# Two tile statistics in every head of the first cross attention, and four behind its last maxima

## The chip, the cores and the metric

The kernel runs on the eight cores of one Trainium2 chip. Each core computes its share of the output rows, and all eight run the same program. A core has five engines that run side by side and meet only at semaphores: TensorE (PE in the profile, PEld for its weight loads), VectorE (DVE), ScalarE (ACT), GpSimd (POOL) and SyncE (SP), which here starts nearly all transfers. The metric is the device time of one execution in microseconds, taken on the slowest core.

## The reference

The reference is a Perceiver with two blocks over x (2 x 256 x 256) and a context (2 x 4096 x 256). Only two parts of it matter here. The first cross attention has 16 heads of 16 channels:

```python
scores = jnp.einsum('bhqd,bhkd->bhqk', q, k) / jnp.sqrt(jnp.float32(D_K))
scores = jnp.where(m == 0, jnp.float32(NEG_INF), scores)
p_attn = jax.nn.softmax(scores, axis=-1)
x = jnp.einsum('bhqk,bhkd->bhqd', p_attn, v)
```

The second cross attention, later, reads the same context through a layer norm, so it needs mean and variance of each of the 4096 context rows:

```python
m = jnp.mean(x, axis=-1, keepdims=True)
v = jnp.mean(jnp.square(x - m), axis=-1, keepdims=True)
return (x - m) * jax.lax.rsqrt(v + EPS) * g + b
```

Between the two stands a linear recurrence (the scan) whose matrix powers depend on weights alone.

## The kernel before, in words

The program is written by hand, engine by engine. What stands in an engine's block is issued in just that order, and each wait holds up everything behind it on the same engine. No scheduler moves anything.

**The heads.** The first cross attention goes head by head, h = 0 to 15. For a head, the maxima of the scores come first, one head ahead of the exponents: TensorE computes eight blocks of 128 x 1024 scores (`maximum_scores`, L1457) into two wide banks in turn, and VectorE takes the masked row maximum of each (`maxima`, L2141, which the trace shows as a custom instruction of 1.2 us and a short read of its accumulator). TensorE may fill a bank again only when VectorE has taken it (`a_max_taken`). After the eighth block VectorE reduces, and splits the maximum in two (L2151, L2154, L2157); TensorE turns the result (L1467) and ScalarE copies it (L1062) into the queries, on which the exponents of that head wait. The exponents (L1483, L1490 on TensorE, L1076 on ScalarE) and the weighted sums (L1507) of head h are interleaved on TensorE with the maxima of head h + 1, so the engines go in step.

**What rides on the heads.** Two pieces of other work lie between the maxima on VectorE:
- the statistics of the context rows. The context is cut into 8 tiles of four times 128 rows, 32 pieces (e, t). `tile_stat` (L2125) is one BN_STATS on 128 x 256. `STATS` lists all 32 in order; `maxima` takes a slice of it from head `STAT_FROM` = 2 on, and issues one piece behind each of the first maxima of the head. The 32 aggregates (`tile_aggregate`, L2129) come behind the last head.
- one slice of a matrix power of the scan (`power_slice`: L2067, a product of 128 x 512 with both inputs in SBUF, and L2071, its reduction) behind the fourth maximum (`SLICE_AT` = 3) of heads 1 to 14. Head 15 has none.

GpSimd computes other products of the scan during the same heads. In each head it waits for TensorE's weighted sums, copies that head's values (L842), and goes on with a product of 128 x 512 (L867), folds (L859), a product of 128 x 1024 (L876) and folds again.

**SyncE's queue.** The context tiles lie in four places. Tiles 0 to 3 are loaded ahead of the heads, tiles 4 to 7 at heads 8, 10, 12 and 14 when the old tile's statistics are taken (`tile_load`, L672). When all 32 statistics are there, tiles 0 to 3 are loaded again, to be normalised (`sp.wait_ge(tile_st, TILES * 4)`), and behind them SyncE issues six small loads for the scan and the experts, the first of them `WgT`.

**Behind the heads.** VectorE runs the aggregates, two slices (L2067, L2071), then `post_dve` (L624 to L635), which waits for sums that TensorE makes in the last head (L590), two more slices and the reciprocal and shift of the tiles (L2171, L2173). ScalarE takes the square root (L1095) behind its last exponents and normalises tile 0 (L1121) when the shift is ready.

Of the kernel before, what the change touches and what calls it, by code (L numbers as in the profile page):

```python
# [44 lines left out]
H = 16  # L45
# [30 lines left out]
EXP_RING = 3  # L76
ROWS_SCALE = 2048.0
ROWS_LIMIT = 60000.0
STAT_FROM = 2
TILE_LOADS = (8, 10, 12, 14)  # L80

NKC = (S2 + S) // P
# [73 lines left out]
def program(nc, a, out):  # L156

    with ExitStack() as ctx:
# [66 lines left out]
        def part(k, g):  # L225
            return parts[k // 2 % PLACES][:, g, :, k % 2 * 256:k % 2 * 256 + 256]
# [262 lines left out]
        def step_terms(place, c=None):  # L489
            first, _, v = STEP_PLACES[place]  # L490
            v = v.rearrange("p (c m a n) -> p c m a n", m=DC, a=NST, n=NST + 1)
            return v if c is None else v[:, c - first, :, :, :]
# [128 lines left out]
        def post_dve(dve, j):  # L621
            dve.wait_ge(pa_sum, 2 * j + 1)
            if j == 0:
                dve.tensor_scalar(all_masked, DEN[0][:, 0:S], 0.5, None, ALU.is_lt).then_inc(pa_rec, 1)  # L624
                dve.wait_ge(pa_rec, 1)
            dve.scalar_tensor_tensor(out=safe_den[:, j, :], in0=all_masked, scalar=float(S2), in1=DEN[j][:, 0:S],
                                     op0=ALU.mult, op1=ALU.add).then_inc(pa_rec, 1)
            dve.wait_ge(pa_rec, 2 * j + 2)
            dve.reciprocal(recA[:, j, :], safe_den[:, j, :]).then_inc(pa_rec, 1)
            dve.wait_ge(pa_oc, j + 1)  # L630
            dve.scalar_tensor_tensor(out=OC[:, j, :], in0=all_masked, scalar=sumv[:, j:j + 1], in1=OC[:, j, :],
                                     op0=ALU.mult, op1=ALU.add).then_inc(pa_on, 1)
            dve.wait_ge(pa_rec, 2 * j + 3)
            dve.wait_ge(pa_on, 2 * j + 1)
            dve.tensor_tensor(ON[:, j, :], OC[:, j, :], recA[:, j, :], ALU.mult).then_inc(pa_on, 1)  # L635
# [370 lines left out]
        def _(act):  # L1006
# [141 lines left out]
            def sums_taken(i):  # L1148
                m, lo, hi = SUMMED[i]
                act.wait_ge(gate_mm, DC + i + 1)  # L1150
                sums = sums_bank(i).rearrange("p (c n) -> p c n", n=NST)
                if lo == 0:
                    act.activation(ST[:, m, 0, 0, :], sums[:, 0, :], ACT.Copy).then_inc(turned_weights, 1)
                for place, (first, final, _) in enumerate(STEP_PLACES):
                    c0, c1 = max(lo, first), min(hi, final + 1)
                    if c0 < c1:
                        act.activation(step_terms(place)[:, c0 - first:c1 - first, m, :, NST], sums[:, c0 - lo:c1 - lo, :], ACT.Copy)\
                            .then_inc(turned_weights, 1)
# [880 lines left out]
        def _(dve):  # L2039
# [21 lines left out]
            def power_slice(q):  # L2061

                power, r_ = q // 8, q % 8
                x = kP[:, power % 2 * 2, :, :]
                if q:
                    dve.wait_ge(powers, 2 * q)
                dve.tensor_tensor(power_terms, x[:, 2 * r_:2 * r_ + 2, :].unsqueeze(2).broadcast_to([P, 2, NST, NST]),  # L2067
                                  x.rearrange("p k m -> p m k").unsqueeze(1).broadcast_to([P, 2, NST, NST]), ALU.mult)\
                    .then_inc(powers, 1)
                dve.wait_ge(powers, 2 * q + 1)  # L2070
                dve.tensor_reduce(kP[:, (1 - power % 2) * 2, 2 * r_:2 * r_ + 2, :], power_terms, AX.X, ALU.add)\  # L2071
                    .then_inc(powers, 1)
# [23 lines left out]
            def half_piece(i, j):  # L2096
                dve.wait_ge(mask_in[i], 16)
                src = maskw[i].rearrange("p (j y x r) -> p j y x r", j=2, y=2, x=2)
                dst = maskb[:, i // 2, i % 2 * 2048:(i % 2 + 1) * 2048].rearrange("p (j x y r) -> p j y x r", j=2, y=2, x=2)
                ins = dve.tensor_scalar(dst[:, j], src[:, j], 0.0, OFF, ALU.is_equal, ALU.mult)  # L2100
                if j:
                    ins.then_inc(mask_ready, 1)

            for b in range(B):

                for k in range(NPK):
                    dve.wait_ge(kp_h, k + 1)
                    dve.scalar_tensor_tensor(out=part(k, 1), in0=RB[k % 4].rearrange("p (x r) -> p x r", x=2),
                                             scalar=cols[:, C_BK + k // 8:C_BK + k // 8 + 1], in1=part(k, 0),
                                             op0=ALU.add, op1=ALU.subtract).then_inc(kp_l, 1)  # L2110
                    if k in HALF_PIECE_AT:
                        half_piece(*HALF_PIECE_AT[k])
                dve.wait_ge(x_sums, 2 + 8)
                dve.tensor_reduce(xsum, xpart, AX.X, ALU.add).then_inc(x_sums, 1)
                for j in range(2):
                    half_piece(3, j)
                dve.wait_ge(sv_mm, 1)
                dve.tensor_copy(sumv, OP[:, 0:DC]).then_inc(x_sums, 1)
                for q in range(KEY_SLICES, VALUE_SLICES):
                    power_slice(q)  # L2120
                dve.wait_ge(kp_d[0], KEYS_STORED)

                def tile_stat(e, t):
                    dve.wait_ge(stat_in[e % 4], (e // 4 + 1) * 16)
                    dve.bn_stats(cstats[:, e, t, :], ctile[:, e % 4, t, :]).then_inc(tile_st, 1)  # L2125

                def tile_aggregate(e, t):
                    dve.wait_ge(tile_st, e * 4 + t + 1)
                    dve.bn_aggr(cmv[:, e * 4 + t, :], cstats[:, e, t, :]).then_inc(tile_ag, 1)  # L2129


                STATS = [(e, t) for e in range(TILES) for t in range(4)]

                def maxima(h):
                    g = b * H + h
                    h0 = h - STAT_FROM
                    stats_ = STATS[h0 * len(STATS) // (H - STAT_FROM):(h0 + 1) * len(STATS) // (H - STAT_FROM)] if h0 >= 0 else []
                    for i in range(MAX_STEPS):
                        t, c = divmod(i, 4)
                        dve.wait_ge(a_max_mm, g * MAX_STEPS + i + 1)  # L2140
                        dve.tensor_tensor_reduce(unread[i % 2], [WIDE0, WIDE1][i % 2][:, :], maskb[:, t, c * 1024:(c + 1) * 1024],  # L2141
                                                 1.0, NEG, ALU.add, ALU.max, mpart[:, t, c:c + 1])\
                            .then_inc(a_max_taken, 1)
                        if i < len(stats_):
                            tile_stat(*stats_[i])
                        for q in FIRST_HEAD_SLICES.get(i, ()) if h == 0 else ():
                            power_slice(q)
                        if 1 <= h <= HEAD_SLICES and i == SLICE_AT:
                            power_slice(13 + h)
                    dve.wait_ge(a_max_taken, (g + 1) * MAX_STEPS + 2)  # L2150
                    dve.tensor_reduce(nm[:, :], mpart[:, :, :], AX.X, ALU.max, negate=True).then_inc(a_split, 1)  # L2151
                    dve.wait_ge(a_split, g * 3 + 1)
                    dve.wait_ge(a_turned, g + ONE)
                    dve.scalar_tensor_tensor(out=msplit[:, :, 0], in0=nm[:, :], scalar=1 / ROWS_SCALE, in1=limits,  # L2154
                                             op0=ALU.mult, op1=ALU.min).then_inc(a_split, 1)
                    dve.wait_ge(a_split, g * 3 + 2)
                    dve.scalar_tensor_tensor(out=msplit[:, :, 1], in0=msplit[:, :, 0], scalar=-ROWS_SCALE, in1=nm[:, :],  # L2157
                                             op0=ALU.mult, op1=ALU.add).then_inc(a_split, 1)

                dve.wait_ge(consts, 5)  # L2160
                for h in range(H):
                    maxima(h)
                for e, t in STATS:
                    tile_aggregate(e, t)
                for q in range(SLICES - LAST_SLICES, SLICES - 2):
                    power_slice(q)
                post_dve(dve, 0)
                for q in range(SLICES - 2, SLICES):
                    power_slice(q)
# [156 lines left out]
            for n in range(NT * 4):  # L2326
                t, e2 = n // 4, n % 4
# [108 lines left out]
            for p in range(1, PAIRS):  # L2436
                units_taken(p)
                maxima(p)
# [174 lines left out]
```

## Time and profile before

| | |
|---|---|
| median of the two timed runs | 853.76 us (853.30 to 854.23) |
| the profiled execution, its own time | 839.17 us |
| span of its slowest core (core 4) | 837.4 us; the others 831.5 to 834.9 |
| first cross attention's maxima, core 4 | from 60 to 290 us |
| busy in the span | PE 777.1, DVE 618.9, ACT 527.6, POOL 493.3 us |

The profiled execution took 14.59 us less than the median of the timed runs. A row of the timeline gives start, duration, engine, line, operation and tiles; in brackets stands how long the engine sat idle ahead of it, and what released it. `score_bank`, `turn_bank` and `proj_bank` are PSUM; RS, RK, RV, RX, WA, PT, QR and OA are buffers in SBUF.

### The profile page before, as it was taken

Reading aid. Unit: us, or ns where it says so; the run is one execution under the profiler, and the core shown is the slowest. Engines: PE = TensorE matmul, PEld = TensorE weight load, DVE = VectorE, ACT = ScalarE, POOL = GpSimd, SP = SyncE. Lnnn points to the kernel's source line nnn. Section 1 sums busy time; section 2 is a strip of 40 time slices with the busy share of each in tenths; the row PEclk is TensorE's granted clock in tenths of the full one; section 3 lists DMA queues with packets and bytes.
Section 4 is the critical chain, followed back from the end, with each engine's and each line's share of the span. In section 5 each row is a group of like instructions: output and inputs, shape, how many; then the busy total and the mean of one; then the engine's idle time right before and its main releaser. Section 6 shows DMA issues by size and latency. Waiting matters only on the chain.

```text
span 837.4 us, 20272 instructions; the slowest of 8 cores (831.5 to 837.4 us)
## 1 busy us (share of the span) xinstructions
PE 777.1 (93%) x8459; PEld 502.3 (60%) x8492; DVE 618.9 (74%) x982; ACT 527.6 (63%) x886; POOL 493.3 (59%) x404
## 2 busy tenths in 40 slices
PE   5998899999999988979889999999999999989988
PEld 2486232232222238955759696878777786958666
DVE  4589999999999878857376777777777777675342
ACT  2661677676767778774478676867676767752222
POOL 3897586767676845940029584858677684941000
PEclk9999999999999999999999999999999999999989
DMA  8962311121210402287000000000000000520000
GB/s 239 338 178 71 109 38 40 54 55 39 67 52 23 128 14 90 77 293 234 2 20 3 20 2 20 2 21 2 21 2 22 2 3 1 176 101 2 2 1 9
DMA packets 31410, 53.83 MB, mean 64 GB/s; under 512 B 3613, under 2 KB 24271, under 8 KB 30288
## 3 DMA queue, kind: packets, MB, share of 16 engines
q1 hardware_dynamic: 31318, 52.53, 20.4%
q8 instruction: 67, 1.10, 0.6%
q14 instruction: 25, 0.20, 0.1%
HBM read 43.44 MB, written 9.08 MB: 63 GB/s over the span
## 4 chain that ended last, share of the span: by engine, by line
PE 71%; DVE 18%; DMA 5%; issue 3%; ACT 2%; SPq 1%; POOL 0%; DVEq 0%; ACTq 0%; POOLq 0%
PE score_bank L1714 8%; PE turn_bank L1777 7%; PE proj_bank L1507 7%; PE score_bank L1719 6%; DVE WA L2370 6%; PE proj_bank L1719 4%; PE turn_bank L1483 4%; PE score_bank L1457 3%; PE score_bank L1765 3%; PE turn_bank L1490 3%; PE proj_bank L1714 2%; DVE RK L2141 2%; DVE RS L2067 2%; PE proj_bank L1483 2%; DMA RX<-ctxT_dram 2%
## 5 line engine op out<-in xcount | busy, mean ns | idle before, releaser
L985 POOL TENSOR_TENSOR RV<-RV,RS 128x960 f32<-128x960 f32 x72 | 154.8, 2150 | 8.9 <-POOL RV L985 0.4
L976 POOL TENSOR_TENSOR RS<-RS 128x960 f32<-128x960 f32 (+1 forms) x31 | 57.9, 1878 | 124.4 <-ACT RS L1224 124.4
L859 POOL TENSOR_TENSOR RK<-RK 128x256 f32<-128x256 f32 (+1 forms) x141 | 98.1, 695 | 11.1
L1232 ACT ACTIVATE RS<-RS 128x960 f32<-128x960 f32 x96 | 90.3, 958 | 9.8 <-DVE RS L2346 8.1
L2141 DVE CUSTOM_DVE_ANT_0 RK<-score_bank,RS 128x1024 bf16<-128x1024 f32 x64 | 78.2, 1222 | 14.6 <-PE score_bank L1457 14.2
L1276 ACT ACTIVATE RS<-score_bank 128x960 f32<-128x960 f32 x64 | 62.2, 971 | 40.7 <-DVE WA L2370 24.8
L2141 DVE CUSTOM_DVE_ANT_0 OA<-score_bank,RS 128x1024 bf16<-128x1024 f32 x64 | 77.8, 1216 | 2.0 <-PE score_bank L1457 2.0
L2346 DVE TENSOR_TENSOR RS<-RS,turn_bank 128x960 f32<-128x960 f32 x65 | 73.2, 1145 | 3.9 <-ACT RS L1224 3.9
L1714 PE MATMUL score_bank<-RX,RS 128*128 128x512 f16 x288 | 66.1, 379 | 6.6 <-ACT RS L1276 6.3
L1076 ACT ACTIVATE RK<-turn_bank 128x512 f32<-128x512 f32 x104 | 59.6, 593 | 14.6 <-PE proj_bank L1490 7.1
L2370 DVE TENSOR_TENSOR WA<-score_bank,WA 128x960 f32<-128x960 f32 x48 | 55.5, 1156 | 9.3 <-PE score_bank L1765 6.0
L1507 PE MATMUL proj_bank<-RK,RS 128*32 128x256 f32 x640 | 60.7, 391 | 0.0
L2353 DVE SCALAR_TENSOR_TENSOR RK<-score_bank,RK 128x512 f16<-128x512 f32 (+1 forms) x56 | 37.1, 675 | 27.5 <-ACT RK L1239 27.5
L1719 PE MATMUL score_bank<-RS,RX 128*128 128x128 f16 x960 | 56.2, 219 | 0.0
L1457 PE MATMUL score_bank<-RS,PT 64*128 64x512 f16 x256 | 48.9, 379 | 7.2 <-DVE mpart L2141 6.1
L1719 PEld LDWEIGHTS score_bank<-RS,RX 128*128 128x128 f16 x960 | 54.4, 98 | 0.0
L1765 PE MATMUL score_bank<-RK 64*128 64x160 f16 x1152 | 49.2, 233 | 5.2 <-ACT RS L1276 5.0
L1483 PE MATMUL turn_bank<-RK,QR 128*128 128x512 bf16 x144 | 50.2, 383 | 3.5 <-issue 3.2
L1076 ACT ACTIVATE PT<-turn_bank 128x512 f32<-128x512 f32 x62 | 35.9, 595 | 27.0 <-PE proj_bank L1490 15.1
L1714 PEld LDWEIGHTS score_bank<-RX,RS 128*128 128x128 f16 x288 | 27.4, 98 | 39.2 <-issue 7.9
L1490 PE MATMUL turn_bank<-PT,RS 64*128 64x256 f16 x332 | 48.3, 274 | 0.0
L1765 PEld LDWEIGHTS score_bank<-RK 64*128 64x128 f16 x1152 | 40.0, 95 | 13.8 <-ACT RS L1276 10.6
(411 smaller groups left out, 1779.5 us busy)
## 6 DMA issues: line engine op xcount, KB each, us to landing
RX<-ctx_dram SPq DMA_DIRECT2D x16, 512.0 KB, 6.8
RX<-ctxT_dram SPq DMA_DIRECT2D x4, 1024.0 KB, 13.8
RS<-key_parts SPq DMA_DIRECT2D x32, 128.0 KB
RX<-context_normed SPq DMA_DIRECT2D x8, 512.0 KB, 6.3
RS<-mask_dram SPq DMA_DIRECT2D x3, 1024.0 KB, 18.8
RK<-pairW_dram SPq DMA_DIRECT2D x7, 384.0 KB, 3.4
RS<-key_parts SPq DMA_DIRECT2D x32, 64.0 KB
RV<-ew_dram SPq DMA_DIRECT2D x1, 2048.0 KB
```

What stands on the lines that cost most here:

```text
L859: tap(lambda: pool.tensor_tensor(dst, lo, hi, ALU.add))
L985: pool.tensor_tensor(run, step(0) if s_ == 1 else run, step(s_), ALU.add).then_inc(c_acc, 1)
L1076: act.activation(expS[n % 8], exp_bank(h, n), ACT.Exp).then_inc(a_exp, 1)
L1232: act.activation(step(s_), step(s_), ACT.Exp, scale=SCL).then_inc(c_exp, 1)
L1457: mm = pe.matmul([WIDE0, WIDE1][i % 2][:, x * 512:(x + 1) * 512], qryS[rows_, u, t * P:(t + 1) * P], keyS[rows_, u, c * 512:(c + 1) * 512] ...
L1483: pe.matmul(exp_bank(h, m), identb, maskT[:, 2 * m:2 * m + 2, :].rearrange("p k q -> p (k q)"), start=True, stop=False, skip_group_check=True)
L1507: mm = pe.matmul(OT[32 * c:32 * c + 32, 0:S], VH[:, v, k, :], expS[k // 2 % 8][:, k % 2 * S:(k % 2 + 1) * S], start=k < 4, stop=k >= 28, s ...
L1714: mm = pe.matmul(bank[:, lo:hi], w, x, start=st, stop=sp_)
L1719: mm = pe.matmul(bank[:, kk * P:(kk + 1) * P], x, w, start=st, stop=sp_)
L1765: mm = pe.matmul(step_bank(s_)[:, u, i * NQ:(i + 1) * NQ], keyP[head, gk, k * P:(k + 1) * P], keyP[head, gq, S2 + S:S2 + S + NQ], start=(n ...
L2141: dve.tensor_tensor_reduce(unread[i % 2], [WIDE0, WIDE1][i % 2][:, :], maskb[:, t, c * 1024:(c + 1) * 1024], 1.0, NEG, ALU.add, ALU.max, m ...
L2370: dve.tensor_tensor(run, step_bank(s_), run, ALU.max).then_inc(c_run, 1)
```

## The change

`maxima` took as many statistics as an even division of 32 over 14 heads gives: two in ten heads, three in heads 5, 8, 12 and 15. Now every head from 2 to 15 takes two, 28 in all, and the four that are left are issued behind head 15, ahead of the aggregates. The same 32 statistics are taken in the same order.

```diff
-STAT_FROM = 2
+STAT_FROM, HEAD_STATS = 2, 2
...
-                    stats_ = STATS[h0 * len(STATS) // (H - STAT_FROM):(h0 + 1) * len(STATS) // (H - STAT_FROM)] if h0 >= 0 else []
+                    stats_ = STATS[h0 * HEAD_STATS:(h0 + 1) * HEAD_STATS] if h0 >= 0 else []
...
                 for h in range(H):
                     maxima(h)
+                for e, t in STATS[(H - STAT_FROM) * HEAD_STATS:]:
+                    tile_stat(e, t)
                 for e, t in STATS:
                     tile_aggregate(e, t)
```

The other engines' instructions stay as they are. VectorE in head 5, from the second statistic to the slice, before (a row with `ISA OA` or `ISA RK` is one maximum, `ISA mpart` its accumulator's read):

```order
L2125 BN_STATS RS<-RX 128x6 [waits stat_tile_in_1]
L2141 ISA OA,mpart<-score_bank,RS 128x1024 [waits a_max_mm]
L2141 ISA mpart 128x1
L2125 BN_STATS RS<-RX 128x6 [waits stat_tile_in_2]
L2141 ISA RK,mpart<-score_bank,RS 128x1024 [waits a_max_mm]
L2141 ISA mpart 128x1
L2067 TENSOR_TENSOR RS<-RS 128x512 [waits scan_powers]
```

and now:

```order
L2125 BN_STATS RS<-RX 128x6 [waits stat_tile_in_1]
L2141 ISA OA,mpart<-score_bank,RS 128x1024 [waits a_max_mm]
L2141 ISA mpart 128x1
L2141 ISA RK,mpart<-score_bank,RS 128x1024 [waits a_max_mm]
L2141 ISA mpart 128x1
L2067 TENSOR_TENSOR RS<-RS 128x512 [waits scan_powers]
```

One BN_STATS less stands ahead of the slice; heads 8 and 12 change in the same way, and head 15, which has no slice, loses its third too.

VectorE behind the last maxima, before:

```order
L2157 SCALAR_TENSOR_TENSOR QR<-QR,nm 128x2 [waits a_split]
L2129 BN_AGGR RS<-RS 128x2 [waits tile_stat] x32
L2067 TENSOR_TENSOR RS<-RS 128x512 [waits scan_powers]
L2071 TENSOR_REDUCE RS<-RS 128x32 [waits scan_powers]
L2067 TENSOR_TENSOR RS<-RS 128x512 [waits scan_powers]
L2071 TENSOR_REDUCE RS<-RS 128x32 [waits scan_powers]
L624 TENSOR_SCALAR RS<-score_bank 128x256 [waits post_summed]
```

and now:

```order
L2157 SCALAR_TENSOR_TENSOR QR<-QR,nm 128x2 [waits a_split]
L2125 BN_STATS RS<-RX 128x6 [waits stat_tile_in_3] x4
L2129 BN_AGGR RS<-RS 128x2 [waits tile_stat] x32
L2067 TENSOR_TENSOR RS<-RS 128x512 [waits scan_powers]
L2071 TENSOR_REDUCE RS<-RS 128x32 [waits scan_powers]
L2067 TENSOR_TENSOR RS<-RS 128x512 [waits scan_powers]
L2071 TENSOR_REDUCE RS<-RS 128x32 [waits scan_powers]
L624 TENSOR_SCALAR RS<-score_bank 128x256 [waits post_summed]
```

Four BN_STATS, those of tile 7, stand between the split of the last maxima and the aggregates; SyncE's second load of tiles 0 to 3 waits for the last of them.

## Rows read from the trace of the kernel before

**Rows 1.** Timeline of VectorE: first reduction behind each head's eighth maximum (L2151).
```profile
124.80 0.16 DVE L2151 TENSOR_REDUCE nm<-mpart 128x2 f32<-128x10 f32 x1
...
138.19 0.16 DVE L2151 TENSOR_REDUCE nm<-mpart 128x2 f32<-128x10 f32 x1
...
152.41 0.16 DVE L2151 TENSOR_REDUCE nm<-mpart 128x2 f32<-128x10 f32 x1
...
166.10 0.17 DVE L2151 TENSOR_REDUCE nm<-mpart 128x2 f32<-128x10 f32 x1
...
275.50 0.16 DVE L2151 TENSOR_REDUCE nm<-mpart 128x2 f32<-128x10 f32 x1
...
288.89 0.16 DVE L2151 TENSOR_REDUCE nm<-mpart 128x2 f32<-128x10 f32 x1
```
**Rows 2.** Timelines of VectorE and GpSimd: slice and product, head 4, then 5.
```profile
131.49 1.03 DVE L2067 TENSOR_TENSOR RS<-RS 128x512 f32<-128x512 f32 x1
...
131.53 2.13 POOL L867 TENSOR_TENSOR RK<-scan_transition,WA 128x512 f32<-128x512 f32 x1
...
143.63 0.42 DVE L2125 BATCH_NORM_STATS2 RS<-RX 128x6 f32<-128x256 f32 x1
...
144.93 1.28 POOL L867 TENSOR_TENSOR RK<-scan_transition,WA 128x512 f32<-128x512 f32 x1
...
145.10 1.99 DVE L2067 TENSOR_TENSOR RS<-RS 128x512 f32<-128x512 f32 x1
```
**Rows 3.** Timeline, heads 4 and 5: idle of VectorE, of GpSimd, and of TensorE.
```profile
136.93 1.23 DVE L2141 CUSTOM_DVE_ANT_0 RK<-score_bank,RS 128x1024 bf16<-128x1024 f32 x1 [0.26 <-PE score_bank L1457]
...
144.36 0.61 POOL L842 COPY RS<-RV 128x512 f32<-128x512 f32 x1 [2.77 <-PE proj_bank L1507]
...
149.00 0.39 PE L1457 MATMUL score_bank<-RS,PT 64*128 64x512 f16 x2 [0.59 <-DVE mpart L2141]
```
**Rows 4.** Timeline of VectorE in head 15: third statistic, and two later maxima.
```profile
280.93 0.42 DVE L2125 BATCH_NORM_STATS2 RS<-RX 128x6 f32<-128x256 f32 x1
...
282.69 1.23 DVE L2141 CUSTOM_DVE_ANT_0 OA<-score_bank,RS 128x1024 bf16<-128x1024 f32 x1 [0.20 <-PE score_bank L1457]
...
287.62 1.23 DVE L2141 CUSTOM_DVE_ANT_0 RK<-score_bank,RS 128x1024 bf16<-128x1024 f32 x1 [0.41 <-PE score_bank L1457]
```
**Rows 5.** Timeline of VectorE behind the last maxima.
```profile
289.93 2.21 DVE L2129 BATCH_NORM_AGGREGATE RS<-RS 128x2 f32<-128x6 f32 x32
292.06 1.64 DVE L2067 TENSOR_TENSOR RS<-RS 128x512 f32<-128x512 f32 x1
...
294.46 1.27 DVE L2067 TENSOR_TENSOR RS<-RS 128x512 f32<-128x512 f32 x1
...
299.40 0.42 DVE L624 TENSOR_SCALAR RS<-score_bank 128x256 f32<-128x256 f32 x1 [2.95 <-PE score_bank L590]
...
315.12 0.75 DVE L2043 BATCH_NORM_STATS2 stats<-X 128x6 f32<-128x256 f32 x2
```
**Rows 6.** Timelines of SyncE's queue and ScalarE: second load of the tiles, and users.
```profile
281.38 2.71 SPq L672 DMA_DIRECT2D RX<-ctx_dram  x4
284.20 0.88 SPq L657 DMA_DIRECT2D RV<-WgT_dram  x1
...
302.15 0.33 SPq L657 DMA_DIRECT2D scan_transition<-window_dram  x1
...
305.63 1.28 ACT L1095 ACT_TABLE_LOAD   x1
...
308.22 2.08 ACT L1121 ACTIVATE RX<-RX,RS 128x256 f32<-128x256 f32 x4
...
321.59 0.47 ACT L1145 ACTIVATE RV<-proj_bank,cols 128x256 f32<-128x256 f32 x1
```
**Rows 7.** The page's list of DMA issues (KB, us to landing), and line L672's landings.
```profile
RX<-ctxT_dram SPq DMA_DIRECT2D x4, 1024.0 KB, 13.8
...
DMA to landing us min/median/max: 3.8/6.8/9.0
```

## The prediction

> **What bounds the kernel now.** I read the chain of waits through the first cross attention first: through most heads it runs over TensorE, but through heads 5, 8 and 12 it stays on VectorE for the whole head. So the question is what those heads cost. The timeline of VectorE answers it. The reduction behind the eighth maximum comes once a head [rows 1]. Between heads 3 and 4, both with two statistics, the starts are 124.80 and 138.19, a period of 13.39 us. Head 5, with three, ends at 152.41, a period of 14.22, and head 6, which has two again, at 166.10, a period of 13.69. The excess is 0.83 + 0.30 = 1.13 us.
>
> A BN_STATS takes 0.42 us [rows 2], and behind one the next instruction starts about 0.33 us later (the two of the layer norm take 0.75 together, of which the second is 0.42 [rows 5]). So one more of them can't by itself be 1.13 us. The rest is in the slice. In head 4 VectorE's product starts at 131.49 and GpSimd's at 131.53: VectorE's takes 1.03 us and GpSimd's is stretched to 2.13. In head 5 the third statistic at 143.63 puts VectorE's product behind GpSimd's, at 145.10 against 144.93, and now it is VectorE's that is stretched, to 1.99, while GpSimd's takes 1.28 [rows 2]. Whichever of the two starts second waits for the other: VectorE loses 0.96 us by coming second, GpSimd 0.85.
>
> The head has little room for that. In a head with two statistics VectorE has 0.26 us of idle left behind the slice [rows 3]. In head 5 it is TensorE that waits 0.59 us ahead of its next block of scores, for VectorE to free the bank [rows 3], and the exponents queued behind that block wait too.
>
> The Trainium skill says the same of the mechanism and adds the condition ("SBUF — State Buffer", "Who interferes with whom"): a VectorE instruction with two SBUF inputs and a GpSimd instruction that reads SBUF exclude each other, and issue order decides who blocks. BN_STATS has one such input, and by that rule a statistic costs nothing but its place in the order. Where the product of the slice is the whole loss, the sum by the rule is 3 x 0.96 = 2.9 us, an estimate from the stretched product; by the period it is 3.4, below, and I go by the period.
>
> **The change, step by step.**
>
> 1. Heads 5, 8 and 12 lose their third statistic. Each becomes what the ten heads with two are, so each gives back 1.13 us: 3 x 1.13 = 3.4 us. The check is one subtraction over all three: from 138.19 to 275.50 are ten heads [rows 1], 137.31 us; at 13.39 each they are 133.90, and the difference is 3.41. TensorE, ScalarE and GpSimd go in step with this, and each head's exponents wait for the maxima, so the whole stage comes forward by that. The bounds: if only the statistic's own 0.33 us came back, it would be 1.0 us; more than 3.4 can't come back, since a head of two statistics is the best there is to compare with. I take 3.4, because the place it comes from is the whole period and not an operation.
>
> 2. Head 15 loses its third statistic too, at no gain. It has no slice, and its period, from 275.50 to 288.89 [rows 1], is 13.39 with three. Just behind the third statistic VectorE is idle again for 0.20 us, and for 0.41 before its last maximum [rows 4]: TensorE, with its exponents, sets that pace.
>
> 3. Four BN_STATS are added behind the last maxima. At 0.33 us each they move the aggregates by 4 x 0.33 = 1.3 us, and with them the two slices. TensorE has its split of the maxima already, so nobody in the heads waits. What waits is `post_dve`, and it had 2.95 us of idle ahead of it, until TensorE's sums of the last head [rows 5]. So 2.95 - 1.3 = 1.6 us of idle are left and the cost is nothing. If that cover went, each further microsecond would be paid in full, since from 299.40 on VectorE has hardly an idle moment until the tiles' shift. The nearest eater is the slices: their products take 1.64 and 1.27 us there [rows 5], against 1.99 for the worst case [rows 2]. Both at 1.99 adds 0.35 + 0.72 = 1.07, and 1.3 + 1.07 = 2.4 is still under 2.95. The lower bound is nothing, the upper, if GpSimd's folds stretched both by a further 0.96, is 1.3 + 1.07 + 1.92 - 2.95 = 1.3 us. I take nothing.
>
> 4. The aggregates are ready for ScalarE 1.3 us nearer to its square root, which starts at 305.63 [rows 6] behind its exponents; the aggregates were done at 292.06, so 13 us of cover go down to some 12.
>
> 5. The second load of tiles 0 to 3 is held to the last statistic, which moves from head 15's third (280.93 + 0.42 = 281.35 [rows 4], issue at 281.38 [rows 6]) to behind the last maxima: 289.93 - 3.4 + 1.4 = 287.9 us in the new kernel's time. The four issues take 2.7 us and the longest such load landed 9.0 us after its issue [rows 7], so the last tile is there at 299.6. ScalarE normalises tile 0 at 308.22 - 3.4 = 304.8 [rows 6]. Cover of 5 us, cost nothing. The six small loads behind them move from 284.20 to about 290.7 and end by 295; the first user of WgT's product is ScalarE at 321.59 - 3.4 [rows 6]. The load of the window, at 302.15, waits for GpSimd and finds the queue empty as before.
>
> 6. The tiles' order and places are the same, and a tile is loaded at heads 8 to 14 with its old tile's statistics long taken: tile 3's last one moves from head 8 to head 9, some 30 us ahead of the load at head 14 that asks for it. The later statistics come later than before, never ahead of their tile.
>
> The sum is -3.4 + 0 + 0 = -3.4 us, on the profiled execution 839.17 - 3.4 = 835.8. Everything behind this attention hangs on its result, so nothing later takes the 3.4 us back. The timed runs' median stands 14.59 us above the profiled execution, which the change does nothing about; on it the forecast is 853.76 - 3.4 = **850.4 us**.
>
> **The rivals.**
>
> A. *The order of the two products tips in every head* (slower). VectorE's slice is ahead of GpSimd's product by 0.04 us in a head of two statistics [rows 2]. Anything that delays VectorE by 0.05 us more decides it, and the price is that of head 5: 1.13 us in each of thirteen heads with two statistics and a slice, 14.7 us in place of 3.4 now, so +11.3 and 865.1 us. Against it: in the trace the ten two-statistic heads all keep the order on all eight cores, also in heads 2, 3 and 4, which follow one another without a head of three between them, and the heads are now alike from head 2 on. For it is only how thin the lead is. The skill's sentence that issue order decides speaks for the price, not for the tipping.
>
> B. *Only the statistic's time returns*: GpSimd comes second now and loses 0.85 us in three more heads, and might become late itself. Then 1.0 us, 852.8. Against it: it waits for TensorE for 2.8 us ahead of its copy in a head [rows 3], so it has three times what it loses.
>
> C. *The tail gives part back*: the four statistics and stretched slices pass the 2.95 us, 1.3 us as worked out, or the loads come late. The slowest 1 MB transfer row is 13.8 us [rows 7]; at twice that, for 2 MB, the tiles would land at 315.5 and ScalarE would be 10.7 us late, +7.3 in the end. Against the second: in this stretch four such loads never took over 9.0 us. The first leaves -2.1 us, 851.7; the second would give 861.1.
>
> D. *The runs stand at another level.* The same program took 839.17 once and 853.76 twice. If the changed kernel is timed at the lower of these, the forecast reads 835.8 with the mechanism unchanged.
>
> **How the numbers follow.** The mechanism as forecast has 0.82, A 0.04, B 0.06, C 0.08. For the level I put 0.75 on that of the timed runs, 0.25 on D, whatever the mechanism. About 2% is what a measurement of this kernel can tell from no change, 17 us; none of A to C passes it (A is +1.3%), and D would only if the two kernels were timed at unlike levels. So faster 0.04, same 0.94, slower 0.02. The likeliest case's own range is 848.5 to 852.5: 850.4 with the spread of the two runs, 0.9 us, and the 1.3 us of the tail on either side. It holds less than 8 in 10 once D is counted, so the range goes down to 834.5 to take in D; upward it ends at 853.5, which holds B and most of C and leaves out A.
>
> **What would show it.** In the changed kernel's trace: periods of 13.39 us from head 2 to head 15 without an exception; all of VectorE's slices in these heads at 1.03 us and none at 1.99; GpSimd's product at 2.13 in heads 5, 8 and 12 too; VectorE's chain no longer whole in any head; idle of some 1.6 us ahead of `post_dve`, and `post_dve` 3.4 us earlier; the tiles' second load issued at about 288 and no wait of ScalarE ahead of its first normalising. Slices at 1.99 in every head would mean A, periods over 13.39 with slices at 1.03 would mean B, no idle ahead of `post_dve` or a wait on a tile C.

## The result: 3.0 us less, at the level of the profiled execution

| | before | changed |
|---|---|---|
| median of the executions timed side by side | 839.49 us (13) | 836.20 us (14) |
| lowest | 838.08 us | 835.00 us |
| ratio, 95% interval | | 0.9964 (0.9953 to 0.9975) |
| span of the slowest core, profiled | 837.4 us (core 4) | 833.6 us (core 1) |

0.0036 of 839.49 is 3.0 us, with an interval of 2.1 to 3.9; 3.4 had been forecast. Executions of one program fall at several levels by the clock that TensorE is granted (most of the changed kernel's at 835 to 836.5 or at 851 to 853 us), and the ratio above compares only those at full clock. The two timed runs shown before the prediction took 853.3 and 854.23; of the next eleven of the same kernel eight took 838 to 840. So the change in time came as forecast and the predicted time, 850.4, stands 14 us too high.

The page of the changed kernel: its first line, and the chain that ended last by engine.

```profile
span 833.6 us, 20305 instructions; the slowest of 8 cores (827.4 to 833.6 us)
...
PE 75%; DVE 12%; DMA 6%; issue 2%; ACT 2%; SPq 1%; POOL 1%; DVEq 0%; ACTq 0%
```

VectorE's share of the chain was 18% in the kernel before and is 12% now: the three whole heads that stood on it are gone. The first reduction behind the eighth maximum, in the timeline of VectorE on core 1 of the changed kernel (heads 3 to 6, then 14 and 15), answer [rows 1]:

```profile
124.90 0.16 DVE L2151 TENSOR_REDUCE nm<-mpart 128x2 f32<-128x10 f32 x1
...
138.29 0.16 DVE L2151 TENSOR_REDUCE nm<-mpart 128x2 f32<-128x10 f32 x1
...
151.69 0.16 DVE L2151 TENSOR_REDUCE nm<-mpart 128x2 f32<-128x10 f32 x1
...
165.08 0.17 DVE L2151 TENSOR_REDUCE nm<-mpart 128x2 f32<-128x10 f32 x1
...
272.23 0.16 DVE L2151 TENSOR_REDUCE nm<-mpart 128x2 f32<-128x10 f32 x1
...
285.62 0.16 DVE L2151 TENSOR_REDUCE nm<-mpart 128x2 f32<-128x10 f32 x1
```

Head 5 takes 151.69 - 138.29 = 13.40 us where it took 14.22, head 6 takes 13.39 where it took 13.69, and from 138.29 to 272.23 are 133.94 us where they were 137.31. That is 3.37 us, and every period from head 3 on is 13.39 or 13.40 on all eight cores. The slice and GpSimd's product in head 5, from the timelines, and all thirteen slices of the heads in one row (count: shortest/median/longest in ns), answer [rows 2]:

```profile
144.98 1.03 DVE L2067 TENSOR_TENSOR RS<-RS 128x512 f32<-128x512 f32 x1
...
145.03 2.13 POOL L867 TENSOR_TENSOR RK<-scan_transition,WA 128x512 f32<-128x512 f32 x1
...
L2067 DVE TENSOR_TENSOR RS<-RS x13: 1027/1032/1033, 104.8 to 265.5; 128x512 f32<-128x512 f32 x13
```

VectorE is first by 0.05 us, as in a head of two before. None of the thirteen is long now; in the kernel before the longest was 2000 ns.

Behind the last maxima, VectorE's timeline, then GpSimd's copies and SyncE's loads, answer [rows 5, 6]:

```profile
286.64 1.40 DVE L2125 BATCH_NORM_STATS2 RS<-RX 128x6 f32<-128x256 f32 x4
287.95 2.20 DVE L2129 BATCH_NORM_AGGREGATE RS<-RS 128x2 f32<-128x6 f32 x32
290.07 1.12 DVE L2067 TENSOR_TENSOR RS<-RS 128x512 f32<-128x512 f32 x1
...
291.95 1.04 DVE L2067 TENSOR_TENSOR RS<-RS 128x512 f32<-128x512 f32 x1
...
296.11 0.42 DVE L624 TENSOR_SCALAR RS<-score_bank 128x256 f32<-128x256 f32 x1 [2.40 <-PE score_bank L590]
...
299.76 0.86 DVE L631 SCALAR_TENSOR_TENSOR RS<-RS,QR 128x256 f32<-128x256 f32 x1 [0.99 <-ACT RS L618]
...
299.13 1.21 POOL L940 COPY RS<-WA 128x256 f32<-128x256 f32 x2
...
288.06 2.63 SPq L672 DMA_DIRECT2D RX<-ctx_dram  x4
290.81 0.68 SPq L657 DMA_DIRECT2D RV<-WgT_dram  x1
```

The four statistics cost 1.3 us of VectorE, as said. The idle ahead of the post-processing is 2.40 us and not 1.6, because the two slices, a little later now, meet GpSimd differently and take 1.12 and 1.04 us in place of 1.64 and 1.27. The second load of the tiles is issued at 288.06, where 287.9 was forecast, and lands before anybody asks. What was not forecast is the instruction at 299.76 (L631, both inputs in SBUF): it takes 0.86 us, where it took 0.68 at the same place in the kernel before. GpSimd's copies and L631 in the kernel before:

```profile
302.25 1.20 POOL L940 COPY RS<-WA 128x256 f32<-128x256 f32 x2
...
303.06 0.68 DVE L631 SCALAR_TENSOR_TENSOR RS<-RS,QR 128x256 f32<-128x256 f32 x1 [0.99 <-ACT RS L618]
```

GpSimd lost more against the two slices, arrives 0.2 us later at its copies (0.63 us ahead of L631, where it was 0.81), and L631 ends in both kernels 0.3 us behind the end of those copies. So about 0.2 us of the 3.4 is given back.

Three stretches make it possible to compare the kernels below by their traces: from head 1's reduction to head 15's (A), from there to the first instruction of the post-processing, L624 (B), and on to the layer norm's first statistics, L2043 (C). They are differences of starts in VectorE's timeline, on one core of each kernel whose TensorE ran at full clock there. Between such cores of one kernel each stretch differs by 0.1 us or less in most kernels, A by up to 0.2 in three of them.

| kernel | A, us | B, us | C, us |
|---|---|---|---|
| before | 190.82 | 10.51 | 15.72 |
| changed | 187.51 | 10.49 | 15.91 |
| third statistic behind the slice | 187.51 | 10.48 | 15.69 |
| GpSimd held back | 188.00 | 10.51 | 15.71 |
| statistics one maximum later | 201.90 | 10.49 | 15.93 |
| one and three by turns | 194.13 | 10.49 | 15.92 |
| tail alone | 190.81 | 10.50 | 15.77 |
| slice into the last head | 187.44 | 10.00 | 15.64 |
| the same, reciprocal later | 187.50 | 10.02 | 15.64 |

### The profile page after: what moved, and what is told of

Its sections match the earlier page's. It is cut to its first block, busy times and chain, and to the rows that moved or that the text cites. A ratio compares the mean times of both kernels' runs of the same rounds, so it can differ in the third digit from the quotient of the medians.

```text
span 833.6 us, 20305 instructions; the slowest of 8 cores (827.4 to 833.6 us)
## 1 busy us (share of the span) xinstructions
PE 784.2 (94%) x8492; PEld 501.9 (60%) x8492; DVE 616.9 (74%) x982; ACT 527.7 (63%) x886; POOL 493.4 (59%) x404
## 4 chain that ended last, share of the span: by engine, by line
PE 75%; DVE 12%; DMA 6%; issue 2%; ACT 2%; SPq 1%; POOL 1%; DVEq 0%; ACTq 0%
PE proj_bank L1507 8%; PE score_bank L1714 8%; PE turn_bank L1777 7%; PE score_bank L1719 6%; DVE WA L2372 6%; PE turn_bank L1483 5%; PE proj_bank L1719 5%; PE score_bank L1457 3%; PE turn_bank L1490 3%; PE score_bank L1765 3%; PE proj_bank L1483 3%; PE proj_bank L1714 2%; DMA context_normed<-RS 2%; DMA RX<-ctxT_dram 2%; PE proj_bank L1490 2%
## 5 line engine op out<-in xcount | busy, mean ns | idle before, releaser
L859 POOL TENSOR_TENSOR RK<-RK 128x256 f32<-128x256 f32 (+1 forms) x141 | 95.1, 675 | 11.1
L1483 PE MATMUL turn_bank<-RK,QR 128*128 128x512 bf16 x166 | 57.2, 386 | 0.1
```

The costliest lines, as they stand in the source:

```text
L859: tap(lambda: pool.tensor_tensor(dst, lo, hi, ALU.add))
L1483: pe.matmul(exp_bank(h, m), identb, maskT[:, 2 * m:2 * m + 2, :].rearrange("p k q -> p (k q)"), start=True, stop=False, skip_group_check=True)
```

## The experiments

Two theories stood against each other. Order: a third statistic costs a head 1.13 us because it puts VectorE's product behind GpSimd's. Work: it costs that because VectorE has too much to do in the head.

**Third statistic behind the slice.** The kernel before, with the third statistic of heads 5, 8, 12 issued after the slice (head 15's at the same place, without a slice).

```diff
-                        if i < len(stats_):
+                        if i < min(2, len(stats_)):
                             tile_stat(*stats_[i])
...
                         if 1 <= h <= HEAD_SLICES and i == SLICE_AT:
                             power_slice(13 + h)
+                            for e, t in stats_[2:]:
+                                tile_stat(e, t)
...
```

> The kernel before with all its counts, three statistics in heads 5, 8, 12 and 15, but the third stands behind the slice and not ahead of it. VectorE does the same work in each head. If the price of a third statistic is that it puts VectorE's product behind GpSimd's (theory O, order), the product stays first at 1.03 us; the statistic's 0.33 us meet the 0.26 us of idle that a head has left behind its slice, so a head costs at most 0.1 us in place of 1.13, and the kernel is 3.1 to 3.4 us faster than before, some 836.3 where before is at 839.5. If the price is the amount of work of VectorE in the head (rival W), the three heads keep periods of 14.22 and 13.69 us and the time is that of before.

Measured: ratio 0.9972 (0.9950 to 0.9994) to before, 2.3 us with an interval of 0.5 to 4.2, wide enough for the 3.4 expected. VectorE's timeline of head 5 (core 7):

```profile
144.34 1.03 DVE L2067 TENSOR_TENSOR RS<-RS 128x512 f32<-128x512 f32 x1
145.41 0.69 DVE L2071 TENSOR_REDUCE RS<-RS 128x32 f32<-128x512 f32 x1
146.01 0.42 DVE L2125 BATCH_NORM_STATS2 RS<-RX 128x6 f32<-128x256 f32 x1
...
151.04 0.17 DVE L2156 TENSOR_REDUCE nm<-mpart 128x2 f32<-128x10 f32 x1
```

The product is first and short, the statistic follows, and A is 187.44 to 187.51 us on the eight cores, just that of the changed kernel, with three statistics in each of the three heads. The heads' whole gain is had without taking a single statistic out of a head. Work has fallen.

**GpSimd held back.** VectorE's program is that of before; GpSimd clears its product's buffer first in heads 5, 8 and 12 and waits for the end of the clearing.

```diff
+HELD = (5, 8, 12)
...
+                    if h + 1 in HELD:
+                        pool.wait_ge(taps, made[0] + ONE)
+                        pool.memset(kTv, 0.0).then_inc(held, 1)
+                        pool.wait_ge(held, HELD.index(h + 1) + 1)
                     vector(*vectors.pop(0))
```

> The kernel before, VectorE's program untouched. GpSimd alone does one more thing: in the heads in which VectorE takes three statistics and a slice (5, 8, 12) it clears the buffer of its product (128 x 512) just before it writes the product there, some 0.5 us, which puts the product behind VectorE's slice. GpSimd waits 2.8 us for TensorE in each head, so this costs it nothing. Theory O: VectorE's product takes 1.03 us in those three heads as in the others, the third statistic is nearly free, and the time is 3.1 to 3.4 us under before. Rival W: VectorE has as much to do as before, so nothing changes. If clearing itself excludes VectorE, its cost shows as a longer maximum or statistic at that place.

Measured: ratio 0.9985 (0.9963 to 1.0008), which alone would say little. The trace says it (core 5, head 5: the third statistic, then VectorE's product, GpSimd's clearing and its product of 128 x 512, its product of 128 x 1024, and VectorE's split of the maxima; lines are those of this kernel, six or two further down):

```profile
142.24 0.42 DVE L2131 BATCH_NORM_STATS2 RS<-RX 128x6 f32<-128x256 f32 x1
...
143.71 1.04 DVE L2073 TENSOR_TENSOR RS<-RS 128x512 f32<-128x512 f32 x1
...
143.52 0.53 POOL L905 MEMSET RK<- 128x512 f32 x1
144.12 1.77 POOL L869 TENSOR_TENSOR RK<-scan_transition,WA 128x512 f32<-128x512 f32 x1
...
147.99 2.83 POOL L878 TENSOR_TENSOR RK<-RS 128x1024 f32<-128x1024 f32 x1
...
150.40 0.44 DVE L2160 SCALAR_TENSOR_TENSOR QR<-nm,QR 128x2 f16<-128x2 f32 x1
```

With the same instructions on VectorE in the same order, three statistics ahead of the slice, its product takes 1.04 us and A is 188.00: 2.8 of the 3.3 us come back by moving GpSimd alone. The clearing overlaps the product for 0.34 us and does not hold it up. What stays is 0.17 us a head (13.56 - 13.39, in the period behind each head of three). L2160, the first product of the split, accounts for it in size: it takes 0.44 us, against 0.22 in a head of two, and in both it ends with GpSimd's product of 128 x 1024. The same two rows for head 5 of the changed kernel:

```profile
149.26 2.82 POOL L876 TENSOR_TENSOR RK<-RS 128x1024 f32<-128x1024 f32 x1
...
151.89 0.22 DVE L2154 SCALAR_TENSOR_TENSOR QR<-nm,QR 128x2 f16<-128x2 f32 x1
```

That product ends at 147.99 + 2.83 = 150.82 with GpSimd held back and the split at 150.84; here it is 152.08 and 152.11, but the split starts only 0.19 us ahead of that end and not 0.42. That this is all of the rest was not tried apart. In the kernel before, the split behind a head of three takes still longer: there it starts beside GpSimd's fold that follows, which ends at 153.16 us, the split at 153.18. Head 4, a head of two, then head 5:

```profile
138.39 0.22 DVE L2154 SCALAR_TENSOR_TENSOR QR<-nm,QR 128x2 f16<-128x2 f32 x1
...
152.61 0.57 DVE L2154 SCALAR_TENSOR_TENSOR QR<-nm,QR 128x2 f16<-128x2 f32 x1
```

So the lost turn costs VectorE 0.96 us in the product and then 0.35 in the split. With the statistic's 0.33 that is 1.64 us, of which the head's idle takes up some 0.5, and 1.13 is left.

**Statistics one maximum later.** The changed kernel with both statistics one place down.

```diff
-                        if i < len(stats_):
-                            tile_stat(*stats_[i])
+                        if 1 <= i <= len(stats_):
+                            tile_stat(*stats_[i - 1])
```

> The changed kernel, two statistics in each head and four behind the last, but behind the second and third maximum and not the first and second. VectorE's work in each head is the same. The first statistic no longer falls into the 0.7 us that VectorE waits for its second block, so the slice starts about 0.2 us later, against a lead of 0.04 us. Theory O: in all thirteen heads with a slice the product comes second, 1.99 us, and each head pays what head 5 paid, 1.13 us: 13 x 1.13 = 14.7 us over the changed kernel, 11.3 over the kernel before. Rival W, by which only the number of statistics counts: the time of the changed kernel, 3 us under before.

Measured: 849.04 us in its one execution at full clock on all cores, 11.3 us over the median of such executions of before beside it (837.7), as expected; with one execution there is no interval. Heads 4 and 5 on core 4, VectorE's and GpSimd's timelines:

```profile
131.09 1.99 DVE L2067 TENSOR_TENSOR RS<-RS 128x512 f32<-128x512 f32 x1
...
145.59 1.98 DVE L2067 TENSOR_TENSOR RS<-RS 128x512 f32<-128x512 f32 x1
...
145.41 1.27 POOL L867 TENSOR_TENSOR RK<-scan_transition,WA 128x512 f32<-128x512 f32 x1
```

All thirteen products are long, heads 3 to 14 take 14.49 to 14.54 us, and A is 14.4 us over the changed kernel's (14.7 expected) with two statistics in every head, the same number as there. This is rival A of the prediction made to happen: the same two statistics, one maximum later, turn the order in every head.

**One and three by turns.** The changed kernel with one line different.

```diff
-                    stats_ = STATS[h0 * HEAD_STATS:(h0 + 1) * HEAD_STATS] if h0 >= 0 else []
+                    stats_ = STATS[h0 * HEAD_STATS - h0 % 2:(h0 + 1) * HEAD_STATS - (h0 + 1) % 2] if h0 >= 0 else []
```

> The changed kernel with one and three statistics by turns in heads 2 to 15, 28 in all as there, and four behind the last maxima. Six heads with a slice (3, 5, 7, 9, 11, 13) have three. The mean work of a head is that of the changed kernel. Theory O: a head with three tips the order and pays 1.13 us whatever its neighbours, so 6 x 1.13 = 6.8 us over the changed kernel and 3.4 over the kernel before. A rival, that a lighter head ahead makes up for a heavier one: nothing, the time of the changed kernel. In between if part of it is made up.

Measured: ratio 1.0052 (1.0030 to 1.0075), 4.4 us over before, where 3.4 was expected; A is 6.6 us over the changed kernel's (6.8 expected), and periods go 14.22 and 13.68 by turns. The price of a head with three is that of its own order; a light neighbour gives nothing back.

**Tail alone.** Before, with head 15's third statistic moved behind the last maxima.

```diff
+                    if h == H - 1:
+                        stats_ = stats_[0:2]
...
+                tile_stat(*STATS[-1])
                 for e, t in STATS:
                     tile_aggregate(e, t)
```

> The kernel before with three statistics in heads 5, 8 and 12 as they were, but head 15 takes two and the last statistic of all stands behind the last maxima. Only the tail's half of the change, with one statistic in place of four. Theory: head 15's third costs nothing, since TensorE paces that head, so periods stay 13.39, 14.22 and 13.69; behind the last maxima the 2.95 us of idle ahead of the post-processing take up the 0.33 us. The time is that of before, within 0.3 us. Rival, that head 15's third statistic was worth something: up to 1.1 us faster.

Measured: ratio 1.0003 (0.9989 to 1.0018), on another chip, where before takes 888.63 us. Nothing, as expected. This run showed more. On its core 2, and on five others, TensorE was granted 0.81 to 0.82 of its clock in heads 2 to 5 (windows: stretch, length, busy time and count of each engine, then PEclk, DMA share and GB/s), and head 5, with three statistics, looked like this:

```profile
104.00:136.00 32.00, 31.22 (x268) 8.74 (x270) 25.65 (x50) 19.43 (x38) 17.98 (x19) 0.81 0.11 30
136.00:182.00 46.00, 44.83 (x388) 12.47 (x390) 37.49 (x68) 29.15 (x57) 28.58 (x33) 0.82 0.15 43
...
159.17 1.06 DVE L2067 TENSOR_TENSOR RS<-RS 128x512 f32<-128x512 f32 x1
...
159.31 2.06 POOL L867 TENSOR_TENSOR RK<-scan_transition,WA 128x512 f32<-128x512 f32 x1
```

There TensorE paces every head at 15.67 us, head 5 too (151.34 to 167.00); VectorE has time for the third statistic and keeps the lead, 0.14 us. So in these traces a third statistic costs 1.13 us only in heads that TensorE runs at full clock. Heads 8 and 12 of the same core, at full clock, take 14.22 and 14.23 us.

**Six in the last head.** The changed kernel with the last four statistics in head 15.

```diff
-                    stats_ = STATS[h0 * HEAD_STATS:(h0 + 1) * HEAD_STATS] if h0 >= 0 else []
+                    stats_ = STATS[h0 * HEAD_STATS:(h0 + 1) * HEAD_STATS if h < H - 1 else len(STATS)] if h0 >= 0 else []
...
-                for e, t in STATS[(H - STAT_FROM) * HEAD_STATS:]:
-                    tile_stat(e, t)
```

> The changed kernel with the four left-over statistics in head 15, behind its third to sixth maximum, and none behind the last. Head 15 has no slice and VectorE is idle for about 0.4 us ahead of each of its later maxima, so four times 0.33 us should fit: period 13.4 to 13.6. The tail behind the last maxima is that of before, so the stretch from the first instruction of the post-processing to the layer norm should be 15.7 us again and not the 15.9 that it is in the changed kernel. In all 0.2 us less than the changed kernel to 0.2 more. If statistics cost TensorE whatever stands beside them (rival), head 15 grows by 0.3 us for each, 1.3 in all.

Measured: 886.4 us at its median beside 888.63, with no interval. In the trace head 15 takes 13.39 or 13.40 us on all cores with six statistics in it, B is 10.5 and C 15.7, that of before. So a statistic is free in this head, where no slice's order is at stake, and the 0.2 us of the tail belong to the four behind the last maxima.

**A slice into the last head**, on top of the first experiment.

```diff
-HEAD_SLICES = 14
+HEAD_SLICES = 15
...
-                for q in range(SLICES - LAST_SLICES, SLICES - 2):
+                for q in range(SLICES - LAST_SLICES, SLICES - 1):
                     power_slice(q)
                 post_dve(dve, 0)
-                for q in range(SLICES - 2, SLICES):
+                for q in range(SLICES - 1, SLICES):
```

> The kernel of the first experiment (third statistic behind the slice), and the slices of the matrix powers moved up by one: head 15 takes one too, and only one slice instead of two stands between the post-processing of the first eight heads and the tiles' reciprocal. Head 15's VectorE work grows by 1.75 us to some 13.2 us, just under its period of 13.39. If VectorE bounds the stretch behind the post-processing, up to 1.75 us come back; but the reciprocal behind the slice waits for ScalarE's square root, done 0.5 us before VectorE comes to it now, so about 0.5 us is expected, 835.8 where before is at 839.5. If head 15 becomes VectorE-bound, some of it is lost there.

and **the reciprocal later**: the four lines of L2171 and L2173 moved behind L2186.

> The same, and the reciprocal and shift of the tiles, which wait for ScalarE's square root, stand behind the addition of the biases and the product of the taps instead of ahead of them. VectorE then has 1.4 us of other work while ScalarE takes the root, so the whole 1.75 us of the slice should come back: 3.4 + 1.7 = 5.1 us under before, some 834.4 where before is at 839.5. If only the 0.5 us of the run without this reordering comes, something else than VectorE bounds that stretch.

Measured: ratios 0.9954 (0.9930 to 0.9977) and 0.9958 (0.9939 to 0.9978). Neither stretch C shortens by more than 0.08 us: with a slice less in it, VectorE waits for others, and the slice that is left takes 1.46 us beside GpSimd's copies (L940). Its timeline in the first of the two, then in the second (both core 3):

```profile
321.60 0.35 DVE L2173 RECIPROCAL RS<-RS 128x32 f32<-128x32 f32 x1 [0.99 <-ACT RS L1095]
```

```profile
320.60 0.75 DVE L641 TENSOR_TENSOR X<-X,score_bank 128x256 f32<-128x256 f32 x2 [0.58 <-PE score_bank L601]
```

First it is ScalarE's root, and with that out of the way TensorE's biases; the 1.75 us expected of the second run were not VectorE's to give, and that expectation failed. The first run was expected to gain 0.5 us, in C too. It gained them, but at another place, B: 10.0 in place of 10.5. Its number was right by luck. Head 15 now has a slice, VectorE's product is ahead of GpSimd's, and GpSimd's folds no longer meet the split of the last maxima. That instruction in the kernel before, and in this one:

```profile
289.09 0.73 DVE L2154 SCALAR_TENSOR_TENSOR QR<-nm,QR 128x2 f16<-128x2 f32 x1
```

```profile
304.00 0.22 DVE L2156 SCALAR_TENSOR_TENSOR QR<-nm,QR 128x2 f16<-128x2 f32 x1
```

**The changed kernel and its two followers once more**, side by side.

> The changed kernel itself, beside the two that follow, on one chip with them. 3.0 to 3.4 us under before where TensorE runs the heads at full clock in most executions (ratio 0.9960 to 0.9965).

> The kernel of the first experiment again. Its heads are as short as those of the changed kernel and its tail is that of before, 0.2 us shorter, so 3.4 us under before, and not to be told from the changed kernel by time.

> The kernel with the third statistic behind the slice and a slice in head 15 too. By its trace from the first look, head 15's split of the maxima is no longer held up by GpSimd and the stretch to the post-processing is 0.5 us shorter: 3.4 + 0.5 = 3.9 us under before, ratio 0.9953, and 0.7 us under the changed kernel, at the edge of what can be told.

Measured on a third chip, where before takes 860.74 us at its median: medians 857.13, 856.58 and 855.35; ratios 0.9968 (0.9901 to 1.0035), 0.9937 (0.9896 to 0.9977) and 0.9888 (0.9770 to 1.0007). The order of the three is as expected, the intervals overlap, and by time none of them can be called better than another. By their traces the third is some 0.75 us shorter up to the layer norm than the changed kernel (B and C: 0.5 and 0.26), the shortest of the three.

The changed kernel's profiled execution took 855.18 us here and 835.41 in its first traced run. Its A is the same to 0.1 us. The stretch from 400 to 600 us in the windows of both, first here (core 4), then there (core 1):

```profile
400.00:600.00 200.00, 192.96 (x2545) 154.15 (x2544) 129.15 (x150) 129.69 (x181) 108.69 (x53) 0.88 0.03 10
```

```profile
400.00:600.00 200.00, 191.40 (x2836) 154.93 (x2834) 143.32 (x161) 140.58 (x193) 124.47 (x60) 0.98 0.04 12
```

At 0.88 of the clock TensorE got through 2545 matmuls in 200 us, at 0.98 through 2836. 291 matmuls at 14 a microsecond are some 20 us, about what the execution here is longer by: its level is made mainly there, in the second cross attention, where the change has no part. That is not so everywhere. In the traces of *Tail alone* six cores lose 10.5 us in the first heads already (A is 201.3 us on them, 190.8 on the other two), and no trace was taken of the two runs at 853 and 854.

## Why the prediction was right or wrong

- **What bounds, and step 1** (three heads, 3.4 us): right, 3.37 us in the trace. The mechanism, that the order of two products and not the statistic's own time makes the price, was shown from both sides: the order kept with the statistics in place gives the gain (187.51), the order turned without an extra statistic takes it (201.90). The bound below, 1.0 us, and rival B fall with it. One reading was short: "the rest is in the slice" leaves out the split of the maxima, stretched from 0.22 to 0.57 us behind each head of three. The sum by periods held it without naming it. The estimate of 2.9 us, by the products alone, left it out.
- **Step 2** (head 15 gives nothing): right; the tail alone gave 1.0003, and head 15 takes six without growing.
- **Step 3** (four statistics behind the last maxima at no cost): the cover held, 2.40 us of idle where 1.6 was forecast. But "I take nothing" missed a term of 0.2 us: I followed the two slices against GpSimd and not what GpSimd's delay does to L631 later. It was inside the bound of 1.3. That VectorE has "hardly an idle moment" from 299.40 on was misread too: it waits 0.99 us for ScalarE ahead of L631, in both kernels, so the first microsecond past the cover would have been free.
- **Steps 4 to 6** (aggregates, loads, order of the tiles): right in that they cost nothing; the four loads' landing took at most 10.1 us and not 9.0, so the last was there by 300.8, 4 us ahead of ScalarE's first normalising. That starts at 305.13 and not 304.8, behind a wait of 0.22 us, which the prediction had ruled out: not for a tile but for VectorE's shift, late by the 0.2 us above.
- **Rival A** did not happen, and its price was right: 14.4 us measured against 14.7 when it was brought about.
- **How the numbers follow**: this is the step that failed. I gave 0.75 to the level of the two timed runs and 0.25 to D, and predicted 850.4; the time was 836.2, and D's forecast was 835.8. The two runs agreed within 0.9 us and I read that as the kernel's level. What spoke against was on record: the profiled execution's granted clock was 0.982 to 0.988 on all cores and its time 839.17, and 853.76 is 1.7% above it. But nothing on record told that the lower level was the one to come. Later the kernel before stood at 837.7 us at full clock on one chip, and its medians on two others were 860.7 and 888.6, where the fastest executions took 857.0 and 885.3. So two runs are no measure of the level, and no rule for choosing it comes out of these runs. The change in time does not hang on it much: it was 3.0 us beside 3.4. The range held the time only because D was taken into it.

## What to carry to other kernels

Where two engines' instructions exclude each other, look at their starts in the trace before their durations: which comes first, and by how much. Work moved ahead of such an instruction costs what the lost turn costs (here 1.13 us for a statistic of 0.33), and behind it it may be free, so the first remedy is the order and not the amount. A lead of 0.05 us that every head relies on is worth a note beside the code. And forecast the difference between two kernels apart from the level that both stand at: here the first was right and the second 14 us off.

## What the runs showed of the hardware

- A VectorE product with both inputs in SBUF and a GpSimd product that started within 0.2 us of each other ran nearly one after the other: 1.03 us for VectorE's and 2.13 for GpSimd's where VectorE's started first, 1.99 and 1.28 where GpSimd's did. GpSimd's clearing of a buffer, which reads nothing, did not do this (VectorE's product took 1.04 us beside it). The Trainium skill's rule ("SBUF — State Buffer", "Who interferes with whom") says both, a GpSimd instruction that only writes being left out of the exclusion, and the traces agree.
- It reaches the smallest instructions: the first product of the split of the maxima, 128 x 2, took 0.22 us in a head of two and 0.57 or 0.73 where it started beside one of GpSimd's folds.
- At a granted clock of 0.81 to 0.82 a head took 15.67 us, paced by TensorE, and the third statistic was free. What this edit on VectorE was worth depended on the clock that TensorE had in that stretch.
